# Moving the centre tap of a depthwise convolution from VectorE to GpSimd in an eight-core transformer-like layer

## What was changed

The centre tap of the convolution, with the bias, is computed on GpSimd in place of VectorE, in the same shapes. The waits that stood ahead of it on VectorE move to GpSimd with it, and VectorE waits for the last of the four GpSimd instructions before it does the left tap.

```diff
-                    q.wait("v", "ac", A_evh[f][c])
+                    q.wait("g", "ac", A_evh[f][c])
                     if c == 3 and f > 0:
-                        q.wait("v", "pe", PE_w2[f - 1])
-                    q.drain("v")
+                        q.wait("g", "pe", PE_w2[f - 1])
+                    g_t2 = 0
                     for cc in range(c - 3, c + 1):
                         hs = hpre[:, 258 * (cc % 5):258 * (cc % 5 + 1)]
                         hd = h4[:, 256 * cc:256 * (cc + 1)]
-                        q.op("v", lambda e, S, cc=cc, hs=hs, hd=hd: e.tensor_scalar(
-                            hd, hs[:, 1:257], cwt[:, 3 * cc + 1:3 * cc + 2],
-                            cbt[:, cc:cc + 1], OP.mult, OP.add))
+                        g_t2 = q.op("g", lambda e, S, cc=cc, hs=hs, hd=hd:
+                                    e.tensor_scalar(
+                                        hd, hs[:, 1:257], cwt[:, 3 * cc + 1:3 * cc + 2],
+                                        cbt[:, cc:cc + 1], OP.mult, OP.add),
+                                    sem="gp")
+                    q.wait("v", "gp", g_t2)
                     q.drain("v")
```

## The program it belongs to

```python
def _L0_ffn_ref(x, w1, conv_w, conv_b, w2):     # D_MODEL 1024, D_HIDDEN 4096
    h = bit_linear(x, w1)                       # int8-like activations, ternary weights
    h = depthwise_conv1d(h.transpose(0, 2, 1), conv_w, conv_b)   # 3 taps along tokens, + bias
    h = h.transpose(0, 2, 1)
    h = jax.nn.silu(h)
    return bit_linear(h, w2)

x = x + _layernorm(_L0_attn_ref(_layernorm(x, axis=-1), ...), axis=-1)
x = x + _layernorm(_L0_ffn_ref(_layernorm(x, axis=-1), ...), axis=-1)
```

## The kernel as it stood

| what | us |
| --- | --- |
| median of 3 runs | 3398.05 (3395.39 to 3400.21) |
| the profiled execution's own time | 3407.24 |
| its span, slowest core (others 3377.1 and up) | 3405.7 |
| TensorE busy | 1619.9 (48%) |
| VectorE busy | 1607.0 (47%) |
| ScalarE busy | 1226.8 (36%) |
| GpSimd busy | 559.4 (16%) |
| centre tap, line 827, VectorE, 544 instructions | 185.7 |
| left and right tap, lines 835 and 843, VectorE | 227.5 and 227.4 |

### One profiled run, no edit

The page is one execution under the profiler, slowest core; times in us unless marked ns, Lnnn a source line. Parts: engine busy times, 40 slices in busy tenths (PEclk is TensorE's granted clock), DMA queues, the critical chain, the costliest instruction groups (busy, mean ns, idle before and its releaser), DMA issues.

```text
span 3405.7 us, 35519 instructions; the slowest of 8 cores (3377.1 to 3405.7 us)
## 1 busy us (share of the span) xinstructions
PE 1619.9 (48%) x8414; PEld 860.5 (25%) x8464; DVE 1607.0 (47%) x4636; ACT 1226.8 (36%) x1961; POOL 559.4 (16%) x849
## 2 busy tenths in 40 slices
PE   0000013465655555556565656565646565655543
PEld 0000013132423232324242414232323242423130
DVE  1130224736464646464646464646464646364362
ACT  1343333434343434343434343424343434232121
POOL 0000001212020202020202020202020202020102
PEclk9999996667768786878687867686877677767785
DMA  5555630212121212121212121212121212121213
GB/s 173 173 173 173 198 98 19 62 57 72 52 72 53 75 50 75 50 73 52 73 52 75 50 75 50 72 53 69 56 71 53 71 53 59 54 62 50 78 34 99
DMA packets 112700, 260.34 MB, mean 76 GB/s; under 512 B 12656, under 2 KB 12656, under 8 KB 112496
## 3 DMA queue, kind: packets, MB, share of 16 engines
q1 hardware_dynamic: 97808, 212.97, 21.1%
q0 software_dynamic: 10080, 36.70, 3.9%
q10 hardware_dynamic: 4608, 8.39, 0.6%
HBM read 232.85 MB, written 25.17 MB: 76 GB/s over the span
## 4 chain that ended last, share of the span: by engine, by line
DMA 23%; DVE 23%; PE 16%; DVEq 11%; ACT 10%; issue 10%; POOL 3%; POOLq 2%; ACTq 2%; SPq 0%
DMA w2sb<-w2s 14%; DVEq L57 11%; PE pD L991 5%; DVE h L835 5%; PE pE L991 4%; DMA stgF<-w1T 4%; DVE h L843 4%; DVE h L827 3%; PE pE L799 3%; DVE accP L862 2%; DMA stgF<-w2T 2%; DMA w2s<-stgb 2%; POOL h L975 2%; POOLq L57 2%; ACTq L57 1%
## 5 line engine op out<-in xcount | busy, mean ns | idle before, releaser
L991 PE MATMUL pD<-w2sb,h 128*128 128x512 bf16 x1006 | 427.3, 517 | 507.1 <-DMA w2sb<-w2s 359.5
L799 PE MATMUL pE<-xqw,w1t 128*128 128x258 bf16 x4352 | 565.5, 292 | 145.2 <-ACT hpre L808 141.5
L799 PEld LDWEIGHTS pE<-xqw,w1t 128*128 128x128 bf16 x4352 | 449.3, 105 | 255.3 <-issue 166.3
L991 PE MATMUL pE<-w2sb,h 128*128 128x512 bf16 x1008 | 440.6, 531 | 45.4 <-DMA w2sb<-w2s 27.9
L808 ACT ACTIVATE hpre<-pE 128x258 bf16<-128x258 f32 x544 | 184.8, 386 | 520.8 <-DVE h L843 451.8
L975 POOL TENSOR_SCALAR h<-k2i,onec,rccn 128x512 bf16<-128x512 int32 x272 | 270.5, 994 | 616.3 <-ACT k2i L971 572.0
L971 ACT ACTIVATE k2i<-k2f,rcc 128x512 int32<-128x512 bf16 x272 | 196.3, 722 | 390.7 <-DVE k2f L960 278.7
L754 DVE COPY xqw<-xqw 128x8 bf16<-128x8 bf16 x16 | 3.0, 186 | 697.3 <-ACT xqw L747 697.3
L991 PEld LDWEIGHTS pD<-w2sb,h 128*128 128x128 bf16 x1024 | 74.0, 103 | 852.0 <-issue 851.6
L960 DVE TENSOR_TENSOR k2f<-h,bc 128x256 bf16<-128x256 bf16 x544 | 237.1, 475 | 66.8 <-ACT k2i L971 54.3
L827 DVE TENSOR_SCALAR h<-hpre,cwt,cbt 128x256 bf16<-128x256 bf16 x544 | 185.7, 405 | 125.4 <-ACT hpre L808 105.4
(11 more groups left out here) (177 smaller groups left out, 2103.4 us busy)
## 6 DMA issues: line engine op xcount, KB each, us to landing
w2sb<-w2s SPq DMA_DIRECT2D x544, 256.0 KB, 2.7
xin<-x SPq DMA_DIRECT2D x16, 1024.0 KB, 6.1
stgF<-w1T POOLq DMA_DIRECT2D x32, 512.0 KB, 4.1
stgF<-w1T SPq DMA_DIRECT2D x32, 512.0 KB, 4.5
stgF<-w2T POOLq DMA_DIRECT2D x32, 512.0 KB, 4.2
stgF<-w2T SPq DMA_DIRECT2D x32, 512.0 KB, 4.5
out<-stgF SPq DMA_DIRECT2D x32, 512.0 KB, 3.1
w2s<-stgb ACTq DMA_DIRECT2D x16, 256.0 KB, 4.4
```

The lines of the kernel that those rows point to most:

```text
L799: lambda e, S, c=c, k=k, off=off, pf=pf: e.matmul(pE[:, off:off + 258], w1t[:, 4096 * k + 128 * c:4096 * k + 128 * (c + 1)], xqv[:, pf, k, :],
L991: coff=coff: e.matmul(bank[:, 512 * jj:512 * (jj + 1)], h4[:, 256 * c + 128 * s:256 * c + 128 * (s + 1)], w2sb[:, coff:coff + 512], start= ...
```

## Forecast, written ahead of the run

VectorE paces the first-matmul part of each window. 1.6 + 1.5 + 1.6 - 1.1 = 3.6 us a window, times 17 about 60 us, less a sixth 50 us: 3448 us, 8 in 10 between 3412 and 3490.

## Timing with the edit

Slower: a run takes 3.2% more time than it did.

The changed kernel takes 3510.23 us (median of 8 runs, 3505.05 to 3513.54) against 3400.81 us for the kernel before (8 runs, 3395.39 to 3410.88): 109.4 us more, a ratio of 1.0316 with a 95% interval of 1.0302 to 1.033. It is slower, as forecast, but by more than twice the 50 us that were forecast. The page and the rows of the changed kernel come from an execution of 3529.91 us in which cores 0 to 3 had a lower granted TensorE clock than the others (0.72 against 0.77); the distances of the left taps on core 0 and on the undisturbed core 5 agree all the same (7.21 to 7.22 us in mid-window).

What follows compares the result with a forecast made beforehand.

Steps and rivals of the forecast that it cites:

- serial chain: First-matmul part of each window: the moved centre tap stays in the chain from the last eviction to the left tap.
- hand-over: Between GpSimd's four centre taps and VectorE's left tap: 0.15 us was put down for it.
- the paced groups: Four groups a window where VectorE sets the pace: left tap 0.4 us later in each, +1.6 us a window.
- The seventh of a window's eight groups: VectorE comes late from the recurrence while the slots are full; GpSimd works meanwhile, gaining 1.1 us a window.
- The first group: Head of each window: centre taps queue behind GpSimd's residual additions, +1.5 us.
- The second: Second group of a window, VectorE idle before the tap: pays the difference of engines, about 0.8 us.
- The third: Third group of a window, VectorE idle before the tap: pays the difference of engines, about 0.8 us.
- A sixth: Taken off the sum of about 60 us for windows with slack elsewhere, leaving 50 us.
- The way to the other side: Case for faster: GpSimd's four taps take 1.3 us, engines undisturbed, -1 us a window, 3381 us; chance of faster 0.11.

## Looking back

### Why the prediction was right in direction and half the size

The forecast was 3448 us (between 3412 and 3490), 50 us more than before; the kernel took 3510.2 us, 109 us more. The distances below are those between the left taps of one group of four chunks and the next.

- That the centre tap stays in a serial chain was right, and it is the main cause. ScalarE evicts the matmul's chunks into five slots, one more than the four of a group. So three evictions may start only when the right tap of the group before is done; then come the centre taps, then the left tap. On VectorE the four centre taps took 1.12 us right behind the maxima; on GpSimd they take 2.44 us, of which VectorE stands idle for most. They start 0.68 us sooner, since they need not queue behind the maxima, but take 1.32 us longer and need a hand-over that is 0.08 us longer than VectorE's own step, so the left tap comes 0.72 us later, and a mid-window group goes from 6.50 to 7.21 us. With eight slots in place of five, so that evictions and centre taps run ahead, the changed kernel takes 3361.6 us, under the 3384.8 us of the old one with eight slots: the loss of 109 us turns into a gain of 23 us. With two of four taps moved, the engines side by side, it was 3386.9 against 3398.5 us, no slower than before (ratio 0.9956 to 1.0).
- The term that was mis-sized most is the paced groups: 0.4 us each was forecast for four in a window, 0.71 us was measured, 1.2 us a window more. The left tap came 3.71 us after the start of the evictions, not 3.35. The estimate took 485 ns for a GpSimd tap, from a line through the durations of 2 and 512 columns, and 1.9 us for four; it was 540 ns (2.16 us for four), and 0.28 us came on top beside VectorE's maxima, where 0.2 us had been allowed. Without the maxima the four took 2.16 us. The hand-over was right at 0.15 us. (The 2.92 us that stood for the left tap before is the end of the centre taps; the left tap started at 2.99 us.)
- The seventh of a window's eight groups was the step that failed in kind. It was to gain 1.1 us, because GpSimd could work while VectorE was still busy with the recurrence of the next tile. The distance fell by 0.2 us: beside VectorE's fp32 operations the four taps took 3.0 to 3.9 us in place of 2.16, so the left tap came 0.95 us after the end of the recurrence in place of 1.29, and the recurrence itself took 4.76 us in place of 4.50 (medians). The forecast had put the disturbance at nothing here. With this group alone moved the kernel took 3397.9 us, no different from before (ratio 0.9991 to 1.0017). The gain that didn't come is 0.9 us a window, 15 us in all.
- The first group was forecast at 1.5 us more, for queueing behind GpSimd's residual additions; it was 1.6 us. The second was put at 0.8 us and cost 1.1, which is the bare difference of the engines (6.94 against 5.80 us where VectorE has nothing to do between). The third was put at 0.8 and cost 0.8: 7.03 against 6.23 us, with VectorE's first copies and maxima between in both.
- A sixth was taken off for slack elsewhere, 10 us. None showed: 4.6 us in the distances and 1.6 ahead of the first left tap, 17 times, make 106 of the 109.4 us measured, where the forecast had 3.6 us a window. So 44 of the 59 us that were missing lie in the windows, 10 us in this deduction, and the rest was not traced.
- The way to the other side, a GpSimd group of 1.3 us without disturbance, didn't come near: no group of four on core 0 took less than 2.15 us.

The Trainium skill, GPSIMD Engine Reference, section 3.1 (Elementwise — side-by-side cycle accounting), gives GpSimd 1.96 times VectorE's time for an fp32 addition of two inputs with 2048 elements. For this kernel's bf16 multiply-and-add of one input with 256 elements the trace has a like ratio, 1.93: 2.16 against 1.12 us for the same four instructions. The same page, section 1 (Specifications), says that GpSimd's SBUF interfaces are shared with VectorE, with contention from VectorE instructions that run in a 2-port perf mode or have two SBUF inputs. The runs agree for the maxima, which have two inputs: 2.44 us for the four taps beside them, 2.16 without them.

### What to carry to other kernels

Before moving work to an idle engine, follow the buffer that the work fills or frees: if every step from its release to its next use is serial, the slower engine's extra time, less what it can start earlier, is paid in each round, however idle it is (here 0.71 us a group, and 1.13 us where nothing stood ahead on the faster engine). Then either deepen the buffer so that the work can run ahead (here a loss of 109 us became a gain of 23 us), or split the work so that both engines do it at once and the later one ends where the old one did (here the loss was gone). Don't count in full a lead that comes from running beside a busy VectorE, unless a row shows both engines at work together: here 0.2 us were left of 1.1.

### What the runs showed of the hardware

- GpSimd's tensor_scalar on 128x256 bf16 took 540 ns in a row of four with VectorE idle (2.16 us for four). Of four that began beside the last two-input bf16 maxima, the first took 0.83 us and the others 0.55, 2.44 us together. Beside fp32 instructions with two inputs, or beside the two-input taps, one took about 0.95 us, and beside the scan 1.23 us (up to 3.67 and 3.61 us for the four in the rows shown).
- The disturbance goes both ways. Two-input VectorE taps of 480 ns each (1.67 us for four) took 1.96 us for four beside GpSimd's taps: two of the four took 0.61 and 0.62 us, the others 0.48. The recurrence went from 4.50 to 4.76 us.
- In the kernel before, VectorE's own four centre taps took 3.41 us in place of 1.12 at the head of a window, and ended 0.6 us after GpSimd's fp32 residual additions did. The slow one was the second of the four: it took 2.38 us (0.34 in other groups), began within 0.1 us of the second addition and ended within 0.1 us of its end.
